# Four moves in the order of work of an eight-core attention and FFN block

## The diff under test

Four things are moved. In the first head the last four value products of token tile 3 go behind the keys `("K", 0, 1)`, with the evacuation of their bank, and the remainder of the first queries' weights goes from VectorE to GpSimd. In head 13 the two projections W of the pair change places. In the last head the output group `("O", 13, 1)` stands between the first and the second group of transposes, and ScalarE rounds the weights of `("O", 14, ...)` one step earlier. One of w2's ternary pieces is cut ahead of `x1_of(1)` and not behind the first FFN evacuation.

```diff
--- before.py
+++ after.py
-EARLY = (("V", 0, 0), ("V", 0, 1), ("K", 0, 0), ("Q", 0, 0), ("K", 0, 1))
+EARLY = (("V", 0, 0), ("K", 0, 0), ("Q", 0, 0), ("K", 0, 1), ("V", 0, 1))
...
@@ steps(h), h == LAST: order of TensorE
-        return [s[0], ("O", h - 3, 1), s[1], ("O", h - 2, 0), ("Z", h - 1, 0), ("Z", h - 1, 1), t[0], t[1], t[2],
-                ("O", h - 2, 1), ("Z", h, 1), ("Z", h, 0), ("O", h - 1, 0), ("O", h, 0),
+        return [s[0], ("O", h - 3, 1), s[1], ("O", h - 2, 0), ("Z", h - 1, 0), ("Z", h - 1, 1), t[0], ("O", h - 2, 1),
+                t[1], t[2], ("Z", h, 1), ("Z", h, 0), ("O", h - 1, 0), ("O", h, 0),
...
-    return ahead + mean + [*y, ("Z", h, 0), ("W", h - 1, 0), ("W", h, 0)] + outputs(h)
+    w = [("W", h, 0), ("W", h - 1, 0)] if h == LAST - 2 else [("W", h - 1, 0), ("W", h, 0)]
+    return ahead + mean + [*y, ("Z", h, 0), *w] + outputs(h)
@@ vector_steps(h)
+    if h == LAST - 2:
+        return order + [*y, ("W", h, 0), *values_in(h), ("W", h - 1, 0)]
@@ scalar_steps(h)
-        return [s[0], s[1], ("Z", h - 1, 0), ("o", h, 0), t[0], t[1], t[2], ("o", h + 1, 0), ("Z", h, 0), *y, ("W", h - 1, 1),
+        return [s[0], ("o", h, 0), s[1], ("Z", h - 1, 0), t[0], t[1], t[2], ("o", h + 1, 0), ("Z", h, 0), *y, ("W", h - 1, 1),
...
-    order += [*y, ("W", h - 1, 0), *values_in(h), ("W", h, 0)]
+    order += [*y, ("W", h, 0), ("W", h - 1, 0)] if h == LAST - 2 else [*y, ("W", h - 1, 0), *values_in(h), ("W", h, 0)]
@@ the ring of two accumulators keeps its order
-RING = [op for op in PE_ORDER if op[0] == "Q" or op[0] == "V" and op[2] != QUAD or op[0] == "K" and op[2] == 0 and op[1]
+RING = [("V", 0, 0), ("V", 0, 1)]
+RING += [op for op in PE_ORDER if op[0] == "Q" or op[0] == "V" and op[2] != QUAD and op not in RING or op[0] == "K" and op[2] == 0 and op[1]
...
-FFN_EVACUATIONS = (("up", 0), ("cut", 2), ("up", 1), ("x", 1), ("cut", 1), ("up", 2), ("x1", 0), ("cut", 2), ("up", 3),
+FFN_EVACUATIONS = (("up", 0), ("cut", 1), ("up", 1), ("x", 1), ("cut", 1), ("up", 2), ("x1", 0), ("cut", 2), ("up", 3),
@@ GpSimd
             def kq_lo(n):
-                if n == 1:
-                    pool.wait_ge(s_kq, 1)
...
+            def first_q_lo():
+                pool.wait_ge(s_xn0, len(VECTOR_NORMS))
+                pool.wait_ge(s_kq0_hi, 2)
+                nc.gpsimd.tensor_tensor(w_kqo[:, 0, 1, D:2 * D], raw_kqo[:, D:2 * D], f32(w_kqo[:, 0, 0, D:2 * D]),
+                                        ALU.subtract).then_inc(s_kq, 1)
...
+            first_q_lo()
             kq_lo(1)
@@ ScalarE
             kq_hi(1)
-            result_hi(("V", 0, 1))
             result_hi(("K", 0, 0))
             v_hi(1)
             result_hi(("Q", 0, 0))
             result_hi(("K", 0, 1))
+            result_hi(("V", 0, 1))
@@ VectorE
-            first_kq_lo(0)
+            first_k_lo()
             result_lo(("V", 0, 0))
             early_norm(6)
             early_norm(7)
-            first_kq_lo(1)
             for n in range(SUMS_OF + 1, KT):
                 x_lo(n)
-            result_lo(("V", 0, 1))
             result_lo(("K", 0, 0))
             result_lo(("Q", 0, 0))
             result_lo(("K", 0, 1))
+            result_lo(("V", 0, 1))
...
+            cut_w2(1)
             x1_of(1)
             x1_statistics(1)
             x1_norm(1)
@@ TensorE
-            first_values(3)
+            first_values(3, range(2))
             for n in range(4, 6):
                 x_transpose(n)
...
             queries(("Q", 0, 0))
             keys(("K", 0, 1))
+            first_values(3, range(2, 3))
...
-                        project_weighed(h // 2, [(0, 0), (0, 1), (0, 2), (1, 0), (0, 3), (1, 1), (1, 2), (1, 3)])
+                        a, b = (1, 0) if h == LAST - 2 else (0, 1)
+                        project_weighed(h // 2, [(a, 0), (a, 1), (a, 2), (b, 0), (a, 3), (b, 1), (b, 2), (b, 3)])
```

More of the change, by code:

```diff
@@ L845, in first_v_lo, with first_k_lo @@
                                         ALU.subtract).then_inc(s_v0[half], 1)
[L847 to L850, removed]
+            def first_k_lo():
+                dve.wait_ge(s_kq0_hi, 1)
+                nc.vector.tensor_tensor(w_kqo[:, 0, 1, 0:D], raw_kqo[:, 0:D], f32(w_kqo[:, 0, 0, 0:D]), ALU.subtract
+                                        ).then_inc(s_k0, 1)
             def x_lo(n):
@@ L1080, in final, with cut_w2 @@
                                                ALU.add).then_inc(s_fin, 1)
+            w2_cuts = [0]
+            def cut_w2(count):
+                for m in range(w2_cuts[0], w2_cuts[0] + count):
+                    if m in (0, 2 * UPS):
+                        dve.wait_ge(s_w2_again[m // (2 * UPS)], 16)
+                    ternary(CUTS + m)
+                w2_cuts[0] += count
+            cut_w2(1)
             x1_of(1)
@@ L1084, in _ @@
             x1_norm(1)
-            w2_cuts = [0]
             for kind, i in FFN_EVACUATIONS:
@@ L1089, in _ @@
                 elif kind == "cut":
[L1090 to L1094, removed]
+                    cut_w2(i)
                 elif kind == "up":
```

## The computation

```python
def attn(x):
    q = einsum('bsd,hed->bhse', x, W_Q); k = einsum('bsd,hed->bhse', x, W_K); v = einsum('bsd,hed->bhse', x, W_V)
    scores = where(causal, -1e9, einsum('bhse,bhme->bhsm', q, k) / sqrt(128))
    z = einsum('bhsm,bhme->bhse', softmax(scores), v)
    return einsum('bhse,hde->bsd', z, W_O)
def ffn(x):                      # w1q, w3q, w2q: each weight cut to -s, 0 or s, s = mean(abs(w))
    return (silu(x @ w1q.T) * (x @ w3q.T)) @ w2q.T
x = x + layernorm(attn(layernorm(x)))
x = x + layernorm(ffn(layernorm(x)))
```

## The kernel as it stood

| | us |
|---|---|
| median of 3 runs | 354.67 |
| lowest and highest | 354.6, 356.38 |
| the profiled execution's own time | 354.56 |
| its span | 352.8 |
| PE busy (matmuls) | 344.4 (98%) |
| DVE busy | 261.5 (74%) |
| ACT busy | 160.2 (45%) |
| POOL busy | 91.1 (26%) |

### Profiler output for the unedited kernel

The page is one execution under the profiler, slowest core; times in us unless marked ns, Lnnn a source line. Parts: engine busy times, 40 slices in busy tenths (PEclk is TensorE's granted clock), DMA queues, the critical chain, the costliest instruction groups (busy, mean ns, idle before and its releaser), DMA issues.

```text
span 352.8 us, 5308 instructions; the slowest of 8 cores (351.8 to 352.8 us)
## 1 busy us (share of the span) xinstructions
PE 344.4 (98%) x1991; PEld 301.6 (86%) x1991; DVE 261.5 (74%) x561; ACT 160.2 (45%) x337; POOL 91.1 (26%) x78
## 2 busy tenths in 40 slices
PE   7999999999999999999999999999999999999993
PEld 7988889888888898889888898898888988888882
DVE  6865495989762677875879678767797677878993
ACT  2765572447262353663442635452625445333320
POOL 3442830244222042412240313242400300311001
PEclk9999999999999999999999999999999999999999
DMA  7994374131852021223120011220110403600001
GB/s 205 299 328 158 93 238 180 59 88 34 259 199 81 2 70 39 72 60 91 60 91 0 30 61 59 91 87 3 32 59 2 119 2 127 201 3 0 2 0 59
DMA packets 9097, 32.13 MB, mean 91 GB/s; under 512 B 1136, under 2 KB 1264, under 8 KB 8304
## 3 DMA queue, kind: packets, MB, share of 16 engines
q1 hardware_dynamic: 9072, 31.79, 28.7%
HBM read 31.26 MB, written 0.52 MB: 90 GB/s over the span
## 4 chain that ended last, share of the span: by engine, by line
PE 87%; DVE 8%; POOL 1%; issue 1%; DMA 1%; ACT 1%; POOLq 0%; DVEq 0%
PE score L1149 12%; PE accum L1149 12%; PE accum L1176 9%; PE score L1226 9%; PE accum L1162 7%; PE tp L1294 4%; PE tp L1244 4%; PE accum L1337 3%; PE tp L1337 3%; PE tp L1296 2%; PE accum L1472 2%; PE accum L1265 2%; PE score L1265 2%; PE accum L1185 2%; PE score L1444 2%; PE accum L1204 2%
## 5 line engine op out<-in xcount | busy, mean ns | idle before, releaser
L768 ACT ACTIVATE probs<-score,small 128x512 f32<-128x512 f32 x48 | 32.7, 685 | 55.2 <-DVE small L968 38.5
L617 POOL TENSOR_TENSOR w_kqo<-raw_kqo,w_kqo 128x512 fp32r<-128x512 f32 x16 | 20.7, 1295 | 142.6 <-ACT w_kqo L705 142.6
L1149 PE MATMUL score<-tokens,w_kqo 128*128 128x512 f32 x192 | 47.6, 397 | 0.0
L1149 PE MATMUL accum<-tokens,w_kqo 128*128 128x512 f32 x192 | 46.6, 391 | 0.0
L1149 PEld LDWEIGHTS accum<-tokens,w_kqo 128*128 128x128 f32 x192 | 35.9, 188 | 7.4
L1149 PEld LDWEIGHTS score<-tokens,w_kqo 128*128 128x128 f32 x192 | 35.1, 188 | 6.9
L612 POOL TENSOR_TENSOR w_kqo<-raw_kqo,w_kqo 128x1024 fp32r<-128x1024 f32 x14 | 33.6, 2399 | 13.6 <-ACT w_kqo L695 13.6
L1226 PE MATMUL score<-keys,qt 128*128 128x512 f32 x144 | 36.6, 395 | 0.1
L1176 PE MATMUL accum<-w_v,tokens 128*128 128x512 f32 x144 | 33.5, 392 | 0.0
L1176 PEld LDWEIGHTS accum<-w_v,tokens 128*128 128x128 f32 x144 | 26.8, 188 | 5.5
L1226 PEld LDWEIGHTS score<-keys,qt 128*128 128x128 f32 x144 | 26.3, 188 | 6.0 <-DVE keys L866 0.5
(11 more groups left out here) (173 smaller groups left out, 752.0 us busy)
## 6 DMA issues: line engine op xcount, KB each, us to landing
raw_kqo<-wkqo SPq DMA_DIRECT2D x14, 512.0 KB, 3.8
ternary_f<-w SPq DMA_DIRECT2D x2, 2816.0 KB, 14.5
raw_kqo<-wkqo SPq DMA_DIRECT2D x18, 256.0 KB, 2.7
raw_v<-wv SPq DMA_DIRECT2D x7, 512.0 KB, 3.4
ternary_f<-x SPq DMA_DIRECT2D x8, 256.0 KB, 6.3
ternary_f<-w SPq DMA_DIRECT2D x1, 1536.0 KB, 10.4
tokens_f<-w SPq DMA_DIRECT2D x1, 1536.0 KB, 9.1
ternary_f<-w SPq DMA_DIRECT2D x1, 1280.0 KB, 9.0
```

The source lines that it names most:

```text
L617: nc.gpsimd.tensor_tensor(w_kqo[:, n % 2, 1, 2 * D:3 * D], raw_o(n), f32(w_kqo[:, n % 2, 0, 2 * D:3 * D]), ALU.subtract).then_inc(s_o, 1)
L768: nc.scalar.activation(probs[:, PLACES[n]:PLACES[n] + HALF], score[n][:, :], ACT.Exp, bias=negmax[:, t:t + 1], scale=1.0 if n == 1 else -1 ...
L1149: ins = nc.tensor.matmul(bank(op)[:, :], w_kqo[:, head % 2, a, c * E:(c + 1) * E], xnt[:, b, c, half_of(half)], start=(c == 0 and n == 0), ...
```

## Measured

New time over old: 1.0077, so slower.

The changed kernel takes 357.56 us (median of 5 runs, 357.19 to 357.69) against 354.67 us: slower, at a ratio of 1.0077 with a 95% interval of 1.0062 to 1.0092. The profiled execution took 357.64 us, its span is 355.8 us. The cores no longer agree: in its profile five of them need 353.6 to 353.7 us at a mean clock of 0.995 to 0.999, and three need 355.0, 355.5 and 355.8 us at 0.990 or 0.991.

What follows compares the result with a forecast made beforehand. The prediction took TensorE, 98% busy in its span, to bound the kernel; -0.25 + 0.23 + 0.05 - 0.3 gave about -0.3 us, from 354.67 to 354.4 us, range 353.7 to 355.1 us.

Steps and rivals of the forecast that it cites:

- the term for the last head: Last head: three output products (0.68 us) overrun a 0.34 us hole, transposes about 0.15 us later, 0.63 us scalar work gone: +0.05 us.
- The start: First head: four value products behind the next keys cover a 0.33 us wait of the nine score products: -0.25 us.
- the 0.1 us that was to be given back: First head: VectorE evacuates the moved values (0.69 us) just ahead of the first score reduction, perhaps costing 0.1 us.
- the cost of 0.5 us that was held possible there: First head, the opposing case: late value evacuation holds back the exponentials and the next keys' bank, costing 0.5 us.
- The swapped sums: Head 14: the output group between its score tiles waits for the later sum, pushing the second tile to 284.73: +0.23 us.
- The ternary piece: FFN: the piece fits VectorE's 1.06 us idle time before the sum, closing TensorE's hole at the gated product: -0.3 us.

## Review

### Why the prediction was wrong

The forecast was a gain of 0.3 us, from small terms at four places; the kernel lost 2.9 us. The main cause is the output group that now stands between the last head's transposes. It let a 128x1 addition of VectorE (the last row sums) start just behind a 128x512 subtraction of GpSimd instead of just ahead of it. The addition took 1.22 us instead of 0.15, TensorE stood still for about a microsecond, and on some of the cores its clock then fell to half for some 3 us. With that group moved as the only edit, the kernel took 357.43 us; the whole change with GpSimd made to wait for the addition took 355.03 us.

**The step that failed** is the term for the last head, +0.05 us. It was reasoned that three output products fill a hole of TensorE and overrun it by about 0.15 us, and that the evacuations follow. That much held: the second transposes start 1.15 us behind the first ones instead of 0.96, and with GpSimd made to wait the stretch from the last score tile to the output group of head 14 is 8.22 us against 8.05, so +0.17 us. In the changed kernel, with the collision, it is 9.28 us, so the missed part is another 1.06 us, on every core. What was not looked at is GpSimd beside VectorE: the rounding of 0.63 us that moved was counted only as ScalarE work out of the way. GpSimd's subtraction follows ScalarE's rounding of the last output weights, and in the program that rounding waits for the output group. In the kernel before it starts at 301.57, just behind the group's end at 301.48. With the group earlier, it starts at 301.74, right behind ScalarE's last evacuation of the transposes, and no longer waits. So on core 4 the subtraction moved by 0.17 us (302.28 to 302.45), while VectorE's evacuations moved the addition by 0.37 us (302.15 to 302.52). A lead of 0.13 us became a lag of 0.07.

The addition reads two operands in SBUF. The reciprocal, and the sum into `acc`, which takes its main operand from PSUM, ran at full speed beside the same subtraction in the kernel before (0.17 and 0.75 us). The Trainium skill, "SBUF — State Buffer", section "Who interferes with whom", says that a VectorE instruction with two SBUF inputs contends with a GpSimd instruction that reads SBUF, that the shared ports are an exclusive lock, and that the order of issue decides who blocks. The trace agrees: the addition, issued second, ended 0.02 us after the subtraction, and issued first it took 0.15 us.

**The clock was no term of the sum at all.** All cores had the hole, and in the profiled execution three of eight showed 0.50 of full clock behind it; in each of the five executions three to five cores ended at a mean clock of 0.990 to 0.992, and the others at 0.995 or more. Where the clock fell, the stretch from the output group to the first FFN product takes 11.67 us (core 4) against 10.18 on a core that kept its clock: +1.5 us. Since the time is that of the slowest core, one such core is enough. With four products that do nothing but fill the hole, and the late addition left as it was, no core's clock fell and the kernel took 355.83 us, 1.7 us less than the changed one. The Trainium skill, "TensorE: Matmul & The Clock Gate", Part 1, describes a gate that sets the array's clock by how busy it has been of late, with 1.2 GHz as the lower rate; the filled hole bears that out here. Why the clock fell on some cores and not on others with the same hole was not tested.

**The start** was right. Four value products were put behind the last keys to cover a wait of the nine first score products, -0.25 us forecast. The nine products now take 2.23 us instead of 2.54, 0.3 us less; the 0.1 us that was to be given back behind them does not show, nor does the cost of 0.5 us that was held possible there.

**The swapped sums** were right. With the two weighted sums of head 13 exchanged, the output group between head 14's two score tiles was to wait for the later sum, +0.23 us forecast. The second score tile comes 0.33 us later after its predecessor (1.98 for 1.65), of which its own six products give 0.1 back (1.55 for 1.66), so about +0.2 us from head 14's first scores to the second score tile of head 15 (12.64 against 12.45 on core 1).

**The ternary piece** was wrong. One of w2's pieces (two VectorE instructions, 1.2 us) was moved into VectorE's idle time ahead of the second tile's sum, so that TensorE would no longer wait for a gated product, -0.3 us forecast. That hole closed as argued, which gave 0.22 us back by the products' starts on core 1. But the piece's second instruction, which also reads two operands in SBUF, was already running when GpSimd's power operation started, and that took 1.05 us instead of 0.57; GpSimd's addition just before took 0.36 us instead of 0.22. The power operation takes 1.05 us also in the kernel that keeps this piece moved and has the output group put back, and at most 0.58 us in the one with only the output group moved. The norm of the second tile came so much later that TensorE waited for it, 0.21 us as recorded and 0.36 us by the starts, and the FFN up to the last run of down products takes 27.09 us against 26.98 on core 1: +0.1 us. "It fits into an idle time of 1.06 us" overlooked that VectorE idled for GpSimd, and that the piece slows what ends the gap.

The parts add up: -0.3 + 0.2 + 0.2 + 1.1 + 0.1 = +1.3 us on every core, and 1.5 to 1.7 us for the clock, together 2.8 to 3.0 us; measured 2.9. In the profiles the cores that kept their clock end at 353.6 to 353.7 us, against 351.8 to 352.8 us before.

### What to carry to other kernels

Before moving work by tenths of a microsecond, look in the timeline for VectorE instructions with two SBUF operands that stand close to a GpSimd instruction: which of the two comes first can be worth the length of the longer one, however small the one that waits is. An explicit wait that fixes the good order took back 2.5 us of 2.9 here. Then ask of every hole that a slip could open in TensorE's stream whether the clock survives it, since on several cores the slowest one counts.

### What the runs showed of the hardware

- A 128x1 addition with both operands in SBUF takes 0.15 us, and 1.21 to 1.22 us when it starts 0.07 or 0.08 us behind a GpSimd subtraction of 128x512 that lasts 1.27. The other way round, GpSimd's 128x1 power operation takes 1.05 us instead of 0.57 when it starts 0.13 us behind a VectorE instruction of 0.75 us with two tensors in SBUF as operands.
- The granted clock went from 1.00 to 0.50 in the last 0.4 us of a hole of about one microsecond, in an otherwise full TensorE stream with smaller holes of 0.2 to 0.3 us just ahead: on three of eight cores in one profiled execution and on four of eight in that of the kernel with only the output group moved. It stayed there for more than 3 us although TensorE was busy again. With some 0.9 us of products in the hole it fell on no core.
- A float32 product of the identity with itself, 128 columns, stands twice in the trace and takes 0.22 us (18 records in 2.0 us), not the 0.11 us of a single record.
